# Cross-attention of two layers in one sweep over the context, with a running maximum, in place of two sweeps

**Profiler page.** How to read it: one execution, slowest core, us unless ns; L and a number is a source line. 1 busy time by engine, 2 the same in 40 slices (tenths; PEclk the granted TensorE clock), 3 DMA queues, 4 the chain that set the end, 5 groups by cost and what they waited for, 6 DMA issues and landing times. The chain is left out here.

```text
span 3384.7 us, 75577 instructions
## 1 busy us (share of the span) xinstructions
PE 2779.7 (82%) x28871; PEld 2068.7 (61%) x28872; DVE 2409.4 (71%) x3743; ACT 1988.6 (59%) x3044; POOL 623.8 (18%) x787
## 2 busy tenths in 40 slices
PE   4777998895677799999477673599999999999995
PEld 2445766663444567676233562387878787878874
DVE  7997777675699777777522676577777777777773
ACT  2224998893222499999300471276767777777772
POOL 4431222220000122222001330311111111111110
PEclk9898999996698899999699885699999999999997
DMA  3110001001111010000386541100000000000002
GB/s 141 52 59 19 33 22 34 22 2 46 65 54 54 23 33 22 33 22 1 142 314 266 169 135 69 33 13 14 13 14 13 14 13 14 13 14 13 2 2 81
DMA packets 40813, 177.49 MB, mean 52 GB/s; under 512 B 3916, under 2 KB 4172, under 8 KB 35160
## 3 DMA queue, kind: packets, MB, share of 16 engines
q1 hardware_dynamic: 38336, 167.31, 13.9%
q0 software_dynamic: 2048, 6.29, 0.6%
q10 hardware_dynamic: 152, 0.07, 0.0%
HBM read 173.51 MB, written 0.16 MB: 51 GB/s over the span
## 5 line engine op out<-in xcount | busy, mean ns | idle before, releaser
L1222 DVE TENSOR_TENSOR l3x_plo<-l3x_p,l3x_phi 128x512 f16<-128x512 f32 x392 | 290.7, 742 | 120.2 <-ACT l3x_phi L1083 115.2
L491 DVE TENSOR_TENSOR l0x_plo<-l0x_p,l0x_phi 128x1024 f16<-128x1024 f32 x196 | 271.4, 1394 | 124.9 <-ACT l0x_phi L374 124.9
L491 DVE TENSOR_TENSOR l1x_plo<-l1x_p,l1x_phi 128x1024 f16<-128x1024 f32 x196 | 271.4, 1394 | 121.4 <-ACT l1x_phi L374 121.4
L1082 ACT ACTIVATE l3x_p<-psum,l3x_unscale 128x512 f32<-128x512 f32 x392 | 269.1, 686 | 42.0 <-PE psum L1377 39.4
L1083 ACT ACTIVATE l3x_phi<-psum,l3x_unscale 128x512 f16<-128x512 f32 x392 | 266.8, 680 | 0.0
L1204 DVE TENSOR_REDUCE l3x_maxima<-psum 128x1 f32<-128x448 f32 x448 | 256.5, 614 | 0.3 <-PE psum L1351 0.2
L1304 PE MATMUL psum<-l3x_wvh,l3x_chi 128*128 128x256 f32 x784 | 245.9, 314 | 3.3 <-DVE l3x_maxima L1204 2.7
L1189 DVE TENSOR_TENSOR l3x_klo<-psum,l3x_khi 128x448 f16<-128x448 f32 x224 | 139.8, 625 | 137.4 <-ACT l3x_khi L1057 136.4
L546 DVE TENSOR_REDUCE l1x_chunk_max<-psum 128x1 f32<-128x896 f32 x224 | 227.7, 1083 | 10.9 <-PE psum L658 8.8
L546 DVE TENSOR_REDUCE l0x_chunk_max<-psum 128x1 f32<-128x896 f32 x224 | 227.4, 1083 | 10.4 <-PE psum L658 10.2
L1057 ACT ACTIVATE l3x_khi<-psum 128x448 f16<-128x448 f32 x224 | 121.6, 543 | 189.4 <-PE psum L1304 189.2
(11 more groups left out here) (824 smaller groups left out, 8669.6 us busy)
## 6 DMA issues: line engine op xcount, KB each, us to landing
l1f_up<-w_up SPq DMA_DIRECT2D x32, 1024.0 KB, 11.6
l0x_ctx<-ctxT SPq DMA_DIRECT2D x28, 896.0 KB, 4.7
l1x_ctx<-ctxT SPq DMA_DIRECT2D x28, 896.0 KB, 4.7
l1f_down<-w_down SPq DMA_DIRECT2D x32, 512.0 KB, 10.8
l2x_ctx<-ctxT SPq DMA_DIRECT2D x28, 448.0 KB, 3.8
l2x_ctx<-ctx SPq DMA_DIRECT2D x28, 448.0 KB, 3.5
l3x_ctx<-ctxT SPq DMA_DIRECT2D x14, 896.0 KB, 4.6
l3f_w<-mlps SPq DMA_DIRECT2D x3, 2180.0 KB, 8.5
```

The source lines that it names most:

```text
L491: nc.vector.tensor_tensor(plo[:, tile, cols], p32[:, at % 2], phi[:, tile, cols], ALU.subtract).then_inc(plo_ready, 1)
L1082: nc.scalar.activation(shape(p32[:, at % 2]), src, ACT.Exp, scale=unscale[:, g:g + 1])
L1222: nc.vector.tensor_tensor(plo[:, at % 2], p32[:, at % 2], phi[:, at % 2], ALU.subtract).then_inc(plo_ready, 1)
```

**Old kernel.**

- median of 3 runs: 3375.45 us (3372.65 to 3391.33)
- the profiled execution: 3386.51 us, its span 3384.7 us
- TensorE matmul, busy: 2779.7 us (82%)
- VectorE: 2409.4 us (71%)
- ScalarE: 1988.6 us (59%)
- GpSimd: 623.8 us (18%)
- granted TensorE clock, mean: 0.923 of full speed

**Computes.**

```python
    def _L0_xattn_ref(x1, x2, Wq, bq, Wk, bk, Wv, bv, Wo, bo):
        ...
        NUM_HEADS = 16
        HEAD_DIM = D_MODEL // NUM_HEADS
        ...
        Q = split_heads(x1 @ Wq + bq, SQ)
        K = split_heads(x2 @ Wk + bk, SK)
        V = split_heads(x2 @ Wv + bv, SK)
        scores = jnp.einsum('bhqd,bhkd->bhqk', Q, K) / jnp.sqrt(jnp.asarray(HEAD_DIM, Q.dtype))
        attn = jax.nn.softmax(scores, axis=-1)
        ctx = jnp.einsum('bhqk,bhkd->bhqd', attn, V)
        ctx = ctx.transpose(0, 2, 1, 3).reshape(B, SQ, D_MODEL)
        return ctx @ Wo + bo
    ...
    x = x + _L0_xattn_ref(_layernorm(x, axis=-1), ctx_1024, L0_xattn_Wq, L0_xattn_bq, L0_xattn_Wk, L0_xattn_bk, L0_xattn_Wv, L0_xattn_bv, L0_xattn_Wo, L0_xattn_bo)
```

**Modification.**

`narrow_attention` replaces `cross_attention` for layers 0 and 1. There is one sweep. For each chunk, one chunk ahead of its scores, the keys and values are projected and 32 matmuls (`top`: one head, 448 keys, with 64 of the array's rows each) give the upper parts of the scores, of which VectorE takes the maxima; four to six of them stand in a row in a tile, behind the scores of the next tile. In the last tile GpSimd forms the new running maximum's negative in three parts (`step_max`), TensorE turns them into a row (`shift`), and what was summed so far is scaled by the exponential of the maximum's fall (`acc_scale`). A chunk's products gather in one PSUM bank and are added to `acc` at its end (`gather`). Key and value projections, maxima and shift rows share a ring of three banks. GpSimd takes the second half of each tile's differences (`prob_rest`) and two parts of the values (`value_parts`). The products with the values are three matmuls a head, not two. The context is loaded once, into one buffer instead of two, in place of twice. The matmuls of the sweep's scores themselves are the same. In `wide_attention` one square root became a copy, since the bound that it reads is now gathered as a largest absolute value.

```diff
-def cross_attention(core, name, heads, groups, wq, wk, wv, wo, bq, bk, bv, bo, scale):
+def narrow_attention(core, name, wq, wk, wv, wo, bq, bk, bv, bo, scale):
...
+    heads, dh = 16, 16
...
+    ACC, RING0, RINGS = 4, 5, 3
...
+    TOPS = (5, 6, 6, 6, 5, 4, 0)
+    PMAX = 2 * heads
+    LAST = TPC - 1
+    def tops_of(t):
+        return range(sum(TOPS[0:t]), sum(TOPS[0:t + 1]))
+    order = []
+    for t in range(TPC):
+        if t < 2:
+            order.append(("key", t, t + 2))
+        order.append(("value", t, t))
+        order += [("top", t, n) for n in tops_of(t)]
+        if t == LAST:
+            order += [("shift", t, 0), ("shift", t, 1), ("key", t, 0), ("key", t, 1)]
+    PER = len(order)
...
         @block.gpsimd
...
+            def value_parts(i, st, t):
+                at = tile(st, t)
+                left = vrest[:, at % 2].rearrange("p (h w) -> p h w", h=heads)
+                pool.wait_ge(rest_ready, count(i, TPC, at + 1))
+                nc.gpsimd.tensor_tensor(v[:, st % 2, t, :, dh + 1:AW], left,
+                                        zeros.rearrange("p (h w) -> p h w", h=heads), ALU.add).then_inc(v2_ready, 1)
+                pool.wait_ge(v2_ready, count(i, TPC, at + 1))
+                nc.gpsimd.tensor_tensor(v[:, st % 2, t, :, AW:VW], left, v[:, st % 2, t, :, dh + 1:AW],
                                         ALU.subtract).then_inc(v_ready, 1)
+            def prob_rest(i, st, t):
+                at = tile(st, t)
+                pool.wait_ge(phi_ready, count(i, 2 * TPC, 2 * at + 2 + 2))
+                nc.gpsimd.tensor_tensor(plo[:, at % 2, UW:2 * UW], p32[:, 1], phi[:, at % 2, UW:2 * UW],
+                                        ALU.subtract).then_inc(plo_pool, 1)
+            def step_max(i, st):
+                b = st % 2
+                at = count(i, 4, 4 * st)
+                old, new = maxima[:, b, :, 2], maxima[:, 1 - b, :, 2]
+                pool.wait_ge(top_ready, count(i, 1, st + 1))
+                nc.gpsimd.tensor_tensor(fall[:, b], old, new, ALU.subtract).then_inc(fall_ready, 1)
+                nc.gpsimd.tensor_tensor(negated[:], core.shift_row(heads), new, ALU.subtract).then_inc(max_step, 1)
+                if st > 0:
+                    pool.wait_ge(shift_in_psum, count(i, 2, 2 * st))
+                pool.wait_ge(max_step, at + 1)
+                nc.gpsimd.tensor_tensor(columns(0), by_rows(negated[:]), by_rows(zeros[:, 0:heads]),
+                                        ALU.add).then_inc(max_step, 1)
...
+                pool.wait_ge(max_step, at + 4)
+                nc.gpsimd.tensor_tensor(columns(2), by_rows(rest[:]), columns(1),
+                                        ALU.subtract).then_inc(columns_ready, 1)
+            def acc_scale(i, st):
+                pool.wait_ge(keep_ready, count(i, 1, st + 1))
+                pool.wait_ge(acc_free, count(i, 1, st + 1))
+                nc.gpsimd.tensor_tensor(acc[:], acc[:], keep[:, st % 2].to_broadcast([P, heads, AW]),
+                                        ALU.mult).then_inc(acc_scaled, 1)
+            def slots(i, st, more, loads):
+                for t in range(TPC):
+                    if more:
+                        value_parts(i, st + 1, t)
+                    if loads and t in (2, 4):
+                        lower(i, st + 2, t // 2 - 1)
+                    if t == LAST and more:
+                        step_max(i, st + 1)
+                        prob_rest(i, st + 1, 0)
+                    elif st >= 0 and t < LAST:
+                        prob_rest(i, st, t + 1)
+                    if t == 1 and st >= 0:
+                        acc_scale(i, st)
...
         @block.scalar
...
+            def probs(i, st, t):
+                at = tile(st, t)
+                for u in range(2):
+                    src = ps[:, 2 * u:2 * u + 2, :].rearrange("p a n -> p (a n)")
+                    act.wait_ge(st_full, count(i, 2 * TPC, 2 * at + u + 1))
+                    act.wait_ge(plo_pool if u else plo_ready, count(i, TPC, at + 1))
+                    nc.scalar.activation(p32[:, u], src, ACT.Exp)
+                    nc.scalar.activation(phi[:, at % 2, u * UW:(u + 1) * UW], src, ACT.Exp).then_inc(phi_ready, 1)
+            def slots(i, st, more, more2, loads):
...
         @block.vector
...
+            def top(i, st, t, n):
+                at = piece(st - 1, "top", t, n)
+                h, blk = top_head(n)
+                dve.wait_ge(top_in_psum, count(i, PMAX, PMAX * st + n + 1))
+                nc.vector.tensor_reduce(maxima[:, st % 2, h, blk:blk + 1], ps[:, RING0 + at % RINGS, 0:BLK], AX.X,
+                                        ALU.max).then_inc(ring_free, 1)
+                if n + 1 == PMAX:
+                    dve.wait_ge(ring_free, count(i, PER, RINGS + at + 1))
+                    nc.vector.tensor_reduce(maxima[:, 1 - st % 2, :, 2], maxima[:, st % 2], AX.X,
+                                            ALU.max).then_inc(top_ready, 1)
+            def rows(i, st, k):
+                at = piece(st - 1, "shift", LAST, k)
+                dve.wait_ge(shift_in_psum, count(i, 2, 2 * st + k + 1))
+                nc.vector.tensor_copy(m3row[:, st % 2, k * 512:(k + 1) * 512],
+                                      ps[:, RING0 + at % RINGS, :]).then_inc(ring_free, 1)
+            def prob_rest(i, st, t):
+                at = tile(st, t)
+                dve.wait_ge(phi_ready, count(i, 2 * TPC, 2 * at + 1 + 2))
+                nc.vector.tensor_tensor(plo[:, at % 2, 0:UW], p32[:, 0], phi[:, at % 2, 0:UW],
+                                        ALU.subtract).then_inc(plo_ready, 1)
+            def gather(i, st):
+                n = (heads - 1) * AW
+                dve.wait_ge(pv_done, count(i, TPC, tile(st, TPC)))
+                dve.wait_ge(acc_scaled, count(i, 1, st + 1))
+                flat = acc[:].rearrange("p h w -> p (h w)")[:, 0:n + dh + 1]
+                nc.vector.tensor_tensor(flat, flat, ps[:, ACC, 0:n + dh + 1], ALU.add).then_inc(acc_free, 1)
...
+            def slots(i, st, more, more2, loads):
+                for t in range(TPC):
+                    if t < 2 and more:
+                        key_rest(i, st + 1, t + 2)
+                    if more:
+                        value_rest(i, st + 1, t)
+                        for n in tops_of(t):
+                            top(i, st + 1, t, n)
+                    if FIRST and loads and t in (4, 5):
+                        seen(i, st + 2, t - 4).then_inc(ctx_seen, 1)
+                    if t == LAST and more:
+                        for k in range(2):
+                            rows(i, st + 1, k)
+                    if t == LAST and more2:
+                        key_rest(i, st + 2, 0)
+                    if t == LAST and more:
+                        prob_rest(i, st + 1, 0)
+                    elif st >= 0 and t < LAST:
+                        prob_rest(i, st, t + 1)
+                    if t == LAST and st >= 0:
+                        gather(i, st)
+                    if t == LAST and more2:
+                        key_rest(i, st + 2, 1)
...
         @block.tensor
...
+            def top(i, st, t, n):
+                h, blk = top_head(n)
+                m = h % per
+                rows = slice(m // (per // 2) * 64, (m // (per // 2) + 1) * 64)
+                if n in (0, PMAX // 2):
+                    pe.wait_ge(khi_ready, count(i, 4, 4 * st + (4 if n else 2)))
+                out = free(i, piece(st - 1, "top", t, n))
+                nc.tensor.matmul(out[:, 0:BLK], qh[rows, h // per, m * P:(m + 1) * P],
+                                 khi[rows, st % 2, h // per, blk * BLK:(blk + 1) * BLK],
+                                 start=True, stop=True).then_inc(top_in_psum, 1)
+            def shift(i, st):
+                pe.wait_ge(columns_ready, count(i, 1, st + 1))
+                for k in range(2):
+                    out = free(i, piece(st - 1, "shift", LAST, k))
+                    for j in range(4):
+                        last = nc.tensor.matmul(out[:, j * P:(j + 1) * P], mcols[:, 4 * k + j], identb[:],
+                                                start=(j == 0), stop=True, skip_group_check=True)
+                    last.then_inc(shift_in_psum, 1)
+            def scores(i, st, t, u):
+                b, at = st % 2, tile(st, t)
+                if t == 0 and u == 0:
+                    pe.wait_ge(ring_free, count(i, PER, RINGS + piece(st - 1, "shift", LAST, 1) + 1))
+                pe.wait_ge(phi_ready, count(i, 2 * TPC, 2 * at + u + 1))
+                keys_of = slice(t * P, (t + 1) * P)
+                halves_of = [(r, slice(64 * r, 64 * r + 64), slice(512 * r, 512 * r + 512)) for r in range(2)]
+                for r, rows, cols in halves_of:
+                    nc.tensor.matmul(ps[:, 2 * u + r, :], onesb[rows, :], m3row[rows, b, u * 512:(u + 1) * 512],
+                                     start=True, stop=False, skip_group_check=True)
```

(189 more changed lines are left out.)

558 lines of the change are left out of this document (112 added, 446 removed).

**Forecast.** Three engines near 36 us a chunk, imperfectly overlapped, were taken as 43 us; 13 x 43 plus 28 lead-in and 34 last chunk gave 621 us against 715 a layer, 188 saved for two: 3190 us, 8 in 10 between 3080 and 3290.

**Effect.** Slower: a run takes 5.6% more time than it did.

| | before | after |
|---|---|---|
| median | 3377.22 us (3372.65 to 3391.33) | 3569.46 us (3550.46 to 3589.34) |
| ratio to before | | 1.056, 95% interval 1.049 to 1.064 |
| profiled span | 3384.7 us | 3578.6 us |

The changed kernel is slower by some 190 us, where 188 us faster was forecast.

What follows compares the result with a forecast made beforehand.

Steps and rivals of the forecast that it cites:

- the overlap: New sweep, each chunk: three engines near 36 us, joined by a ring of three banks, overlap incompletely, giving 43 us.
- a wait in the last tile: Last tile of a chunk: the shift stands behind GpSimd's value part and five small steps, some 4 us; TensorE's later work waits.
- Instruction costs: New sweep: maxima 614 ns each, VectorE's half-tile differences 1.42 us, GpSimd's about 2.4 us, value parts 0.67 us.
- TensorE's wait behind the maxima: New sweep: TensorE waits in line behind the maxima, one reason for incomplete overlap; no separate size given.
- The strongest way to the other side: GpSimd's half-tiles and last tile's chain in series with maxima: 51 us a chunk, 3393 us; slower had chance 0.05.

**Why the prediction was wrong.**

The kernel became slower, 3569 us against 3377, because two places in the order of the new queues make TensorE stand behind another engine in every chunk (896 keys, in seven tiles of 128). Those two places cost 262 us, while the single sweep without them is worth only 70. With GpSimd's small steps of the new maximum moved one tile ahead, in front of its difference and value parts, the changed kernel took 3446 us; with the maxima matmuls spread around the scores instead of in a row behind them, 3437 us; with both, 3307 us, less than the kernel before (ratio 0.976, interval 0.969 to 0.984). The gains of 124 and 132 us add, so they are two causes.

The step that failed is the overlap. The forecast took a chunk at 43 us: some 36 for the busiest of three engines that work side by side, some 4 for a wait in the last tile, and some 3 for everything that does not overlap. A chunk took 57.6 us on average, 36.2 with maxima and 21.5 without. The sums of busy time, from which the 36 us came, were nearly right: forecast were 36 to 37 us for VectorE and 33 for GpSimd, and measured, in layer 0 from 400 to 740 us, are 40 and 34 us a chunk.

Point by point:

- *Instruction costs.* Right for the maxima: 614 ns were forecast, 615 measured. GpSimd's half of a tile's difference was put at 2.4 us and measured 2.55, 2.14 when alone. VectorE's half was put at 1.42 us and took 2.01 in the changed kernel, because GpSimd now works on the same kind of operand beside it: 1.22 us with that work taken off GpSimd. The Trainium skill, "SBUF — State Buffer", section "SBUF: two separate sides", says that VectorE, in an operation with two SBUF inputs, and GpSimd, in one that reads SBUF, take a shared pair of ports as an exclusive lock, so that the later one waits for the other's whole instruction. The trace agrees: a VectorE difference that began 0.5 us behind GpSimd's of 2.14 us took 2.75 us, its own 1.2 us and most of the 1.7 that were left. VectorE's extra 0.6 us in each of 196 tiles was missing from the forecast's sum, but it was not the main loss: with all differences on VectorE the kernel came down by only 36 us and the tiles kept their 6.56 us.
- *The tiles with maxima.* The forecast named TensorE's wait behind the maxima but gave it no price of its own; it had to fit into the 3 us that were left. It can be read off: in a tile of six maxima VectorE needs 3.3 us for them, the ring of PSUM banks has three places and one of them is held by the value product, so TensorE takes 2.5 us for three pairs, of which one takes 0.3 us where nothing holds it, and its round is 0.89 (value) + 1.86 (scores) + 2.53 (maxima) + 1.28 (sums) = 6.56 us. Spread around the scores the tile takes 5.55 us, and the stretch with maxima 32.8 us instead of 36.2.
- *The chunk's end.* Here most of the error lies. The forecast counted "some 4 us" of waiting, for GpSimd's value part and the small steps; it left out that GpSimd's difference, 3.2 us, stands in front of both. Measured are 21.5 us between one chunk's last maximum and the next one's first, in which VectorE has 8 to 9 us of work. They consist of the end of the work that TensorE still had, of 5.7 us in which it waits for GpSimd, and behind that in a row of what it had in line: the shift (the matmuls that turn the new maximum into a row for the scores), key products, scores, sums, key products, then key products, value and scores of the next tile. The forecast added the wait to a sum of busy times, as if the other engines could make use of it; but the wait lies in the queue that feeds all three, so everything stops. Moving the small steps ahead cut the wait to 1.5 us and the stretch to 17.0 us.
- *The strongest way to the other side.* The forecast named it: GpSimd's half-tiles and the chain of the last tile in series with the maxima, 51 us a chunk, 3393 us; a slower kernel got one chance in twenty. The chain of the last tile did come in series, and at 57.6 us a chunk it went further. GpSimd's half-tiles were not what held the tiles with maxima: without them these kept their 6.56 us.
- *The clock.* The forecast had no term for it. In layer 0 the rows show the lower level, 1.2 GHz, from just before TensorE's stop to some microseconds behind it. Where matmuls of zeros in the stop kept the clock up, the same 117 matmuls behind it took 10.6 us instead of 13.3. This held in six of layer 0's chunks only, layer 0 became 16 us shorter and layer 1 became 12 us longer, and the kernel took 3571 us instead of 3569. So the low clock has a price of up to 2.7 us a chunk, smaller than that of the stop, and filling the stop did not win it back.

What stays open: with both places mended a chunk takes 47.8 us, not the forecast 43, and the kernel 3307, not 3190 us. In that kernel, as in all the others, every second chunk, where the loop of two chunks goes round, is longer than the other, by 2.3 us on average (49.2 against 46.9), which is about 1.2 of the 4.8 us. In the one chunk of them that was read, TensorE stands 2.2 us between two key products at that place, and the low clock follows; whether it is the loop's turn itself was not tried, nor was the rest taken apart.

**What to carry to other kernels.**

Merging a phase that one engine bounds with a phase that another bounds is worth the difference only if no queue waits: lay out one round of each in-order queue, instruction by instruction, with what each waits for, and take the longest round, not the largest sum of busy times. Here the sums of busy time said some 40 us and the rounds made 57.6. Put instructions that need places in a small ring apart by other work, two at a time, and not in a row longer than the ring. Of a chain that hands a result from engine to engine (maximum, its small steps, the shift), each link belongs at the head of its engine's queue, ahead of long work that nobody waits for yet. Before filler matmuls are judged by a mean clock or by one total, look at each stretch: here they won in one layer what they lost in the other.

**What the runs showed of the hardware.**

- Windows of the same stage, layer 1's routed feed-forward, which no kernel here changed, in three profiled executions (before, changed, and with the small steps ahead; the clock is the first number behind GpSimd's):

```profile
1693.00:1876.00 183.00, 141.92 (x736) 67.29 (x736) 42.93 (x93) 10.70 (x26) 14.88 (x28) 0.98 0.69 267
```

```profile
1855.00:2064.00 209.00, 168.24 (x736) 84.30 (x736) 42.96 (x93) 10.69 (x26) 14.90 (x28) 0.81 0.60 234
```

```profile
1745.00:1929.00 184.00, 142.22 (x738) 67.56 (x738) 43.91 (x94) 10.71 (x26) 14.95 (x28) 0.98 0.70 267
```

  It takes 183 or 209 us, with the clock at 0.98 or 0.81. The longer form came in the changed kernel and in the one with both mendings, the shorter in the five others. It makes 26 of the 194 us between the profiled spans of before and after, which is why the time of both cross-attentions (1549 us before, 1709 after, 1449 with both mendings) says more than the medians. The kernel with both mendings took 3289 and 3292 us in two executions and 3322 and 3328 in two others; the profiled one, with the longer form, is the 3322. That the form changes from one execution to another would fit this, but no kernel has both forms in a trace, and the cause is open.
- With the small steps ahead, one of GpSimd's steps on 16 columns, which takes 0.23 us as a rule, took 1.31 us: it began at 552.12 us, and VectorE's difference of 1.22 us at 552.13. So a small operation can be held up by a long one too.
- The same 117 matmuls behind the stop in a chunk of layer 0, with no pause between them, took 13.28 us at a mean granted clock of 0.78 (changed kernel) and 10.63 us at 1.00 (with the stop filled).
